# First aggregation of a graph kernel: ten of the 49 source ranges fetched by GpSimd, one PSUM bank rearranged

## The edit

In the first aggregation, too, GpSimd now computes row numbers for 14 candidate ranges of a block and fetches ten ranges (one or two of each group of seven) from `parts_table`; TensorE expands the other 39. For that the projection ahead of it also stores its rows to `parts_table` in DRAM. A group has three expansion steps instead of four, the pieces of the sort stand at other steps, and the row buffers are three instead of four. The row of the slot table is turned in the upper half of the bank of the counts, and the bank so freed holds the 256 node numbers that the destination one-hots are compared with; they were read from SBUF before.

```diff
-        self.row_ps = o.psum("row_ps", [P, 1024], BF16)
+        self.row_ps = self.count_ps[:, 256:512].bitcast(BF16)
...
-        fetched = [0 if sorting else 1 + g % 2 for g in range(NG)]
+        fetched = [1 + g % 2 for g in range(NG)]
...
-        bs, cut, banks, bufs = NG * ns, 10 if sorting else 8, 2 if sorting else 3, 4 if sorting else 3
+        bs, cut, banks, bufs, most = NG * ns, 8, 2 if sorting else 3, 3, (GU - min(fetched)) * P
...
+            def number_rows(b, h, n):
+                if n >= 2:
+                    wait_alone(pool, reduced, NG * (b - 1))
+                wait_alone(pool, s.slots_taken, b + 1)
+                units = k.slot_src[:, bass.ds(b, 1), :].rearrange("p b (g u) -> p (b g) u", u=GU)[:, :, GU - FETCHED:GU]
+                pool.tensor_tensor(row_no[:], units, k.first_row[:], ALU.add).then_inc(rows_numbered, 1)
+                wait_alone(pool, rows_numbered, b + 1)
+                pool.tensor_copy(index[h][:], row_no[:]).then_inc(index_made, 1)
+
+            def fetch(b, h, n):
+                if sorting:
+                    number_rows(b, h, n)
+                wait_alone(pool, index_made, b + 1)
+                for g in range(NG):
+                    if n >= 1:
+                        wait_alone(pool, reduced, NG * (b - 1) + g + 1)
+                    for f in range(fetched[g]):
+                        at = FETCHED - fetched[g] + f
+                        pool.indirect_dma_start(got[g][:, f, 0:PARTS * D], None, k.parts_table, bass.IndirectOffsetOnAxis(ap=index[h][:, g, at:at + 1], axis=0)).then_inc(got_landed[g], 16)
...
 # TensorE, first(b)
+                        if i in (1, 2, 4) and sorts(b, 1):
+                            s.scatter(pe, b + 1, n if n == MANY else n + 1, i // 2)
                         if i == 5 and sorts(b, 2):
                             s.count(pe, b + 2, n if n == MANY else n + 2)
-                        if i in (1, 3) and sorts(b, 1):
-                            s.scatter(pe, b + 1, n if n == MANY else n + 1, (i + 1) // 2)
-                        if i == 8 and sorts(b, 1):
+                        if i == 6 and sorts(b, 2):
+                            s.prefix(pe, b + 2, n if n == MANY else n + 2, 0)
+                        if i == 7 and sorts(b, 1):
                             s.turn(pe, b + 1, n if n == MANY else n + 1)
-                        if i == cut - 2 and n >= 1:
+                        if i == cut - 1 and n >= 1:
 # TensorE, second(b)
-                    if i in (cut, cut + 2, cut + 4):
-                        s.prefix(pe, c, m, (i - cut) // 2)
-                    if i == bs - 1:
-                        s.scatter(pe, c, m, 0)
+                    if i in (cut, cut + 2):
+                        s.prefix(pe, c, m, 1 + (i - cut) // 2)
...
 # VectorE, make_hot
-                same_number(dve, hot_d[hot], k.nodes_b[:] if sorting else nodes_ps[:, 0:SW // 2].bitcast(BF16), dst_of[h], g).then_inc(hot_d_made, 1)
+                same_number(dve, hot_d[hot], nodes_ps[:, 0:SW // 2].bitcast(BF16), dst_of[h], g).then_inc(hot_d_made, 1)
 # VectorE, first(b) and second(b)
+                if sorts(b, 1):
+                    s.slots(dve, b + 1, n if n == MANY else n + 1, PIECES - 1)
...
-                if sorts(b, 2):
-                    s.plane(dve, b + 2, h, m, 0)
...
-                    if g == 3 and sorts(b, 2):
-                        s.plane(dve, b + 2, h, m, 1)
-                    if g == 4 and sorts(b, 2):
+                    if g in (3, 4) and sorts(b, 2):
+                        s.plane(dve, b + 2, h, m, g - 3)
+                    if g == 5 and sorts(b, 2):
                         s.choose(dve, b + 2, m)
-                    if g == 5 and sorts(b, 2):
+                    if g == 6 and sorts(b, 2):
                         s.sum_chosen(dve, b + 2, m)
...
-                project(nc, k, "conv1_in", D, k.conv_w[0], feed_norm, False, None, keep_own(k.conv_b[0]), resident=True)
+                project(nc, k, "conv1_in", D, k.conv_w[0], feed_norm, False, k.parts_table, keep_own(k.conv_b[0]), resident=True)
```

More of the change, by code:

```diff
@@ L206, in dram @@
         return nc.dram_tensor(name, shape, dt).ap()
+    k.got_landed = several(NG, lambda name: ctx.enter_context(nc.semaphore(name)), "got_landed")
     k.ident = sb("ident", [P, P])
@@ L805, in conv @@
         cols = D1 if sorting else D
-        fetched = [0 if sorting else 1 + g % 2 for g in range(NG)]
+        fetched = [1 + g % 2 for g in range(NG)]
         steps = [[(u, min(u + 2, GU - n)) for u in range(0, GU - n, 2)] for n in fetched]
         ns = len(steps[0])
-        bs, cut, banks, bufs = NG * ns, 10 if sorting else 8, 2 if sorting else 3, 4 if sorting else 3
-        assert all(len(s) == ns for s in steps) and bs % banks == 0 and bs % bufs == 0
+        bs, cut, banks, bufs, most = NG * ns, 8, 2 if sorting else 3, 3, (GU - min(fetched)) * P
+        assert all(len(s) == ns for s in steps) and 2 * bs % banks == 0 and bs % bufs == 0
         s = Sorting(k, o) if sorting else None
-        slot_row, hot_t, hot_d = several(NG, o.tmp, "slot_row", [P, GU * P], BF16), pair(o.tmp, "hot_t", [P, 2, GU * P], BF16), pair(o.tmp, "hot_d", [P, GU, SW], BF16)
+        slot_row = [o.tmp(f"slot_row{g}", [P, (GU - n) * P], BF16) for g, n in enumerate(fetched)]
+        hot_t, hot_d = pair(o.tmp, "hot_t", [P, 2, most], BF16), pair(o.tmp, "hot_d", [P, GU, SW], BF16)
         rows = several(bufs, o.tmp, "rows", [P, 2, PARTS * D + 2], BF16)
@@ L819, in conv @@
         rows_ps, sums = several(banks, o.psum, "rows_ps", [P, 512]), pair(o.psum, "sums", [P, 512])
-        if not sorting:
-            got, index = [o.tmp(f"got{g}", [P, n, PARTS * D], BF16) for g, n in enumerate(fetched)], pair(o.tmp, "index", [P, NG * FETCHED], U32)
+        got, index = [o.tmp(f"got{g}", [P, n, PARTS * D + 2], BF16) for g, n in enumerate(fetched)], pair(o.tmp, "index", [P, NG, FETCHED], U32)
+        got_landed, done = k.got_landed, 0 if sorting else NB
+        index_made, rows_numbered = o.sems("index_made", "rows_numbered")
+        if sorting:
+            row_no = o.tmp("row_no", [P, NG, FETCHED])
+        else:
             row_of = o.tmp("row_of", [P, NB, NG, FETCHED])
-            got_landed = several(NG, o.sem, "got_landed")
-            rows_numbered, index_made, nodes_kept = o.sems("rows_numbered", "index_made", "nodes_kept")
-            nodes_ps = o.psum("nodes_ps", [P, 512])
+        nodes_kept, nodes_ps = o.sem("nodes_kept"), o.psum("nodes_ps", [P, 512])
         moved_ps = s.slot_ps[:, 256:512] if sorting else o.psum("moved_ps", [P, 512])[:, 256:512]
@@ L909, in _ @@
+            if sorting:
+                pool.wait_ge(begun, 2)
+            for b in range(2):
+                fetch(b, b, b)
+            with pool.Fori(1, NB // 2) as i:
+                for h in range(2):
+                    fetch(2 * i + h, h, MANY)
+            fetch(NB - 1, (NB - 1) % 2, MANY)
+            if not sorting:
                 pool.tensor_tensor(k.x[:], k.x[:], wide(k.conv_b[1][:], 1, [P, WINDOWS, D]), ALU.add)
@@ L935, in reduce @@
                 if i % ns == ns - 1 and fetched[g]:
-                    pe.wait_ge(got_landed[g], 16 * fetched[g] * (b + 1))
-                    here += [(GU - fetched[g] + f, got[g][:, f, :]) for f in range(fetched[g])]
+                    pe.wait_ge(got_landed[g], 16 * fetched[g] * (done + b + 1))
+                    here += [(GU - fetched[g] + f, got[g][:, f, 0:wide_cols]) for f in range(fetched[g])]
                 for u, row in here:
@@ L963, in first @@
                             reduce(b, h, n, i - 2)
+                        if i in (1, 2, 4) and sorts(b, 1):
+                            s.scatter(pe, b + 1, n if n == MANY else n + 1, i // 2)
                         if i == 5 and sorts(b, 2):
                             s.count(pe, b + 2, n if n == MANY else n + 2)
-                        if i in (1, 3) and sorts(b, 1):
-                            s.scatter(pe, b + 1, n if n == MANY else n + 1, (i + 1) // 2)
-                        if i == 8 and sorts(b, 1):
+                        if i == 6 and sorts(b, 2):
+                            s.prefix(pe, b + 2, n if n == MANY else n + 2, 0)
+                        if i == 7 and sorts(b, 1):
                             s.turn(pe, b + 1, n if n == MANY else n + 1)
-                        if i == cut - 2 and n >= 1:
+                        if i == cut - 1 and n >= 1:
                             move(b - 1, n if n == MANY else n - 1)
                 else:
-                    for j in range(1, PIECES):
+                    for j in range(PIECES):
                         if sorts(b, 1):
@@ L976, in first @@
                     s.count(pe, b + 2, n + 2)
+                    s.prefix(pe, b + 2, n + 2, 0)
                     if sorts(b, 1):
@@ L1003, in _, with copy_rows @@
             act.wait_ge(begun, 2)
-            def copy_rows(b, i):
+            def copy_rows(b, h, i):
```

(47 more changed lines are left out.)

4 lines of the change are left out of this document (2 added, 2 removed).

## The program it belongs to

```python
h = jnp.maximum(_layernorm(x), 0.0)            # x: 12500 nodes x 64
# two SAGE layers over 200000 edges (src, dst), dst sorted:
agg  = jax.ops.segment_sum(h[src], dst, num_segments=N)
cnt  = jax.ops.segment_sum(ones, dst, num_segments=N)
mean = agg / jnp.maximum(cnt, 1.0)[:, None]
h1   = relu(mean @ W1l.T + b1 + h @ W1r.T)
x    = x + (mean_of(h1) @ W2l.T + b2 + h1 @ W2r.T)
# then an edge MLP whose messages are averaged by source node:
h   = jnp.maximum(_layernorm(x), 0.0)
msg = relu(concat([h[src], h[dst], edge_attr]) @ W1 + b1) @ W2 + b2
out = x + segment_mean(msg, src)
```

## The kernel as it stood

| what | value |
|---|---|
| time, median of 3 runs | 4643.02 us (4630.84 to 4660.55) |
| the profiled execution: time / span | 4650.08 / 4648.3 us |
| TensorE busy | 3991.3 us (86%) |
| VectorE busy | 3912.1 us (84%) |
| ScalarE busy | 2044.6 us (44%) |
| GpSimd busy | 2116.9 us (46%) |
| mean DMA rate | 117 GB/s |

### Profiler output for the unedited kernel

How to read it: one execution, slowest core, us unless ns; L and a number is a source line. 1 busy time by engine, 2 the same in 40 slices (tenths; PEclk the granted TensorE clock), 3 DMA queues, 4 the chain that set the end, 5 groups by cost and what they waited for, 6 DMA issues and landing times. The chain is left out here.

```text
span 4648.3 us, 183709 instructions
## 1 busy us (share of the span) xinstructions
PE 3991.3 (86%) x71043; PEld 3800.9 (82%) x71043; DVE 3912.1 (84%) x6996; ACT 2044.6 (44%) x4806; POOL 2116.9 (46%) x2144
## 2 busy tenths in 40 slices
PE   0699999999998899999947888888888888888886
PEld 0688888888887899999946888888888888888886
DVE  4688888888886788888874898889898989898997
ACT  2466666666664566666623232223232323232332
POOL 0000000000000566666633777777777777777770
PEclk9899999999997899999966999999999999999999
DMA  2022222222221555554513555555555555555552
GB/s 61 30 71 70 70 70 70 69 69 69 68 68 48 155 117 116 118 117 116 118 23 116 162 166 169 162 159 170 165 168 157 165 161 171 159 173 160 169 147 60
DMA packets 429139, 542.43 MB, mean 117 GB/s; under 512 B 136727, under 2 KB 393935, under 8 KB 428452
## 3 DMA queue, kind: packets, MB, share of 16 engines
q1 hardware_dynamic: 359396, 457.21, 33.9%
q0 software_dynamic: 67840, 77.39, 7.1%
q10 hardware_dynamic: 1426, 0.35, 0.0%
HBM read 462.66 MB, written 72.01 MB: 115 GB/s over the span
## 5 line engine op out<-in xcount | busy, mean ns | idle before, releaser
L1283 POOL DMA_INDIRECT sorted_edges<-edge_rows,edge_index x1590 | 1554.9, 978 | 602.5 <-issue 464.4
L1008 ACT CAST conv_rows<-conv_rows_ps 128x384 bf16<-128x384 f32 (+1 forms) x2597 | 1164.8, 449 | 789.1 <-PE conv_rows_ps L923 780.6
L923 PE MATMUL conv_rows_ps<-parts,conv_hot_t 128*128 128x192 bf16 x9328 | 1201.1, 247 | 74.7 <-DVE conv_hot_t L1072 74.4
L940 PE MATMUL conv_sums<-conv_rows,conv_hot_d 128*128 128x193 bf16 (+1 forms) x9328 | 1203.4, 247 | 3.3 <-DMA conv_got<-parts_table,conv_index 3.3
L923 PEld LDWEIGHTS conv_rows_ps<-parts,conv_hot_t 128*128 128x128 bf16 x9328 | 781.5, 98 | 120.1 <-ACT conv_rows L1008 51.5
L940 PEld LDWEIGHTS conv_sums<-conv_rows,conv_hot_d 128*128 128x128 bf16 x9328 | 815.0, 98 | 4.6 <-DMA conv_got<-parts_table,conv_index 4.0
L1346 PE MATMUL edge_sums<-edge_parts,edge_hot 128*128 128x64 bf16 (+1 forms) x15582 | 574.6, 196 | 191.2 <-DVE acc L1508 172.0
L1346 PEld LDWEIGHTS edge_sums<-edge_parts,edge_hot 128*128 128x128 bf16 x15582 | 532.0, 99 | 208.6 <-DVE acc L1508 147.4
L887 POOL MEMSET acc<- 128x6500 f32 x2 | 11.0, 5514 | 1459.8 <-POOLq L448 1459.8
L901 POOL DMA_INDIRECT conv_got<-parts_table,conv_index x530 | 512.5, 967 | 286.8 <-ACT conv_index L1023 136.5
L1072 DVE TENSOR_SCALAR conv_hot_t<-conv_slot_row,node_of 128x896 bf16<-128x896 bf16 (+2 forms) x1484 | 582.2, 434 | 0.6 <-PE conv_rows_ps L923 0.5
(11 more groups left out here) (175 smaller groups left out, 4725.4 us busy)
## 6 DMA issues: line engine op xcount, KB each, us to landing
conv_slot_row<-slot_rows SPq DMA_DIRECT2D x371, 224.0 KB, 3.4
edge_slot_row<-slot_rows SPq DMA_DIRECT2D x371, 224.0 KB
edge_edges<-sorted_edges SPq DMA_DIRECT2D x371, 224.0 KB
edge_dst_row<-dst_rows SPq DMA_DIRECT2D x265, 192.0 KB
edge_attr<-in_edge_attr SPq DMA_DIRECT2D x260, 192.0 KB
conv_slot_row<-slot_rows SPq DMA_DIRECT2D x212, 192.0 KB
conv_slot_row<-slot_rows SPq DMA_DIRECT2D x159, 160.0 KB
sorted_edges<-edge_rows,edge_index POOLq DMA_INDIRECT x1590
```

Of the source, the lines that this page charges most:

```text
L923: mm = pe.matmul(rows_ps[i % banks][:, at:at + PARTS * D], hot_t[(h + g) % 2][:, v, u * P:(u + 1) * P], k.parts[:, 2 * (GU * g + u) + v].r ...
L940: mm = pe.matmul(sums[h][:, v * wide_cols:(v + 1) * wide_cols], hot_d[(h + g) % 2][:, u, v * P:(v + 1) * P], row, start=(i == 0 and u == 0 ...
L1008: act.copy(rows[i % bufs][:, 0:n, 0:PARTS * D], rows_ps[i % banks][:, 0:n * PARTS * D].rearrange("p (u d) -> p u d", u=n)).then_inc(copied, 1)
L1283: pool.indirect_dma_start(k.sorted, bass.IndirectOffsetOnAxis(ap=index[h][0:used, at:at + 1], axis=0), rows[j][0:used, t, :], None).then_i ...
```

## Timing with the edit

Run time went down by 2.2%.

The changed kernel took 4561.44 us, the median of 10 runs (4516.35 to 4615.24); the kernel before, run beside it, took 4652.72 us (10 runs, 4630.84 to 4682.07). By these medians it is 2.0% faster, 91 us. The ratio is 0.9778, with a 95% interval of 0.9734 to 0.9822: faster by 2.2%. It is taken over the executions within 1.5% of the fastest of their kernel, which leaves out three of the changed kernel's ten.

The account below looks back on a forecast made before the run. The prediction took TensorE to bound the first aggregation, VectorE following closely. It took 1.8 us by 53 blocks, 95 us, less 10 us for table stores and first fetches: 85 us, so 4558 us, between 4520 and 4612 us.

Parts of the forecast that it names:

- the block (21.7 us said): First aggregation: a block goes from 23.5 to 21.7 us, 1.8 us less, 95 us over 53 blocks.
- 1.7 us a block goes, all of it on the path: First aggregation, TensorE: 20 fewer expansion matmuls a block at 84 ns each save 1.7 us, all of it on the path.
- VectorE's shorter one-hots: First aggregation: source one-hots take 363 ns instead of 403 ns, 14 times a block, 0.6 us, leaving VectorE 20.3 us.
- The wait for the ranks: First aggregation: most of VectorE's 1.6 us wait a block for ranks that ScalarE copies should go.
- The idle time kept: First aggregation: TensorE keeps 1.2 us of idle time a block, giving 21.7 us a block.
- TensorE's work was said to be 20.5 us: First aggregation: TensorE needs 20.5 us a block after the removal of 20 expansion matmuls.
- The table and the start: Projection's table stores and the first fetches, for which nothing is ready: an estimated 10 us lost together.
- The rival: First aggregation: VectorE's sort comparisons slow GpSimd's fetches to 2.4 us, TensorE waits, 4710 us; slower by over 1%: 0.07.

## Afterwards

### Why the prediction was right, and which step of it was not

The prediction said 4558 us, 85 us under the 4643 us then measured, and the kernel took 4561 us, 91 us under the 4653 us measured beside it. The gain comes from 1.79 us less in each of 53 blocks of the first aggregation (23.54 to 21.75 us, by the starts of one operation in both traces). The direction, the size and the block (21.7 us said) hold. One step on the way does not, and part of the close number is luck.

**The main cause.** The change makes the two engines that pace each other lighter together: TensorE from 22.2 to 20.3 us of work a block, by 20 expansion matmuls that fetched rows don't need, and VectorE from 20.94 to 20.14 us, mostly by shorter source one-hots. With both loads put back into the changed kernel the block went from 21.75 to 22.83 us, which is 1.08 of the 1.79 us, the part of the gain that these two loads are shown to make. With the matmuls alone it went to 22.71 us, with VectorE's 0.8 us alone to 22.28 us.

**The step that failed: "1.7 us a block goes, all of it on the path".** The prediction priced 20 matmuls at 84 ns and counted them in full. Doing 20 matmuls again in the changed kernel raised TensorE's work by 1.5 us, but the block by only 0.96 us. With VectorE's work at its old level they are worth still less, 0.55 us (22.83 to 22.28 us). Part of a matmul's time fell into waits for VectorE that TensorE has in every block: 0.33 us of it into the wait for the sort's slot comparisons, 0.40 us a block in the changed kernel and 0.07 us with the matmuls back. The sum came out right because terms that the prediction did not count into the block's time filled the gap: VectorE's shorter one-hots, which it had seen only as load taken off VectorE, worth up to 0.53 us once the matmuls are gone, and 0.58 us a block that the runs leave unassigned, between the kernel before in the new order (23.41 us) and the changed kernel with both loads put back (22.83 us). Of the second, 0.44 us are TensorE's waits for VectorE, above all the one for the slot comparisons. It may be the 21 steps in place of 28 with fewer copies by ScalarE, or where matmuls and sort stand among the steps; neither was tried by itself, and this part of the cause stays open.

**The wait for the ranks.** The prediction said that most of VectorE's 1.6 us a block for the ranks should go. It went to zero in the trace. But the order alone, put into the kernel before, gave 0.13 us a block, and 10 us over the whole first aggregation (1217.2 to 1206.9 us). That kernel's whole time doesn't measure it, as its edit also made the second aggregation 45 us longer. VectorE then waited for TensorE's sums and expansions instead, 92.5 us in 900 us where it had been 28.6 us. The idle time was slack that moved.

**The idle time kept.** The prediction kept 1.2 us a block for TensorE; it was 21.75 - 20.31 = 1.44 us, hardly other than the 1.35 us before. That was no measured term but an allowance. TensorE's work was said to be 20.5 us and read 20.31 us. The two misses, 0.24 and 0.19 us, nearly cancel, and that is luck.

**The table and the start.** An estimated 10 us; the first block's sums came 2.8 us later than before, so this term was too large, and no row had stood behind it. By luck it offset a loss elsewhere: in the two profiled executions the rest of the kernel, where the prediction expected no change, lost 6 us.

**GpSimd.** The fetches took 1.04 us each in the changed kernel, near the 0.97 us that the prediction took over from the second aggregation. The rival, 2.4 us a fetch, a figure without a row behind it, and 4710 us in all, did not come. Even with the node numbers read from SBUF a fetch took 1.19 us, and that kernel took 4557 us. So the bank freed in PSUM bought 0.16 us a block at most, and the gain doesn't rest on it.

**Has the limit moved?** With 14 ranges fetched TensorE's work fell by 0.51 us more, but the block by 0.27 us only. The whole time, 4582 us, is within the scatter of the changed kernel's and doesn't resolve that. The two engines' works, 20.3 and 20.1 us, are equal to within 1%, and taking from TensorE's alone no longer pays in full.

### What to carry to other kernels

Where two engines hand double-buffered tiles to each other and have nearly equal work, the block is longer than either's work (here by 1.4 us), and taking time from one of them gives only a part of it: 0.55 us of 1.3 us here while the other was at its old load, 0.96 us of 1.5 us once that was lighter too. It also depends on where in the order the time stands. Price such a change by both engines' work, and count an idle time that a reordering removes as a gain only if the engine that it frees is the one that the other waits for. To find what a change is worth, put back the removed work inside the changed kernel, with the order of everything else untouched, and look at the time of a block in the trace: 52 unchanged blocks took 799.2 to 801.5 us in nine traces, 0.3%, where whole times scattered by 1%. Then look at the other stages too: an edit meant for one stage here made another 45 us longer, and the whole time alone read as no effect.

### What the runs showed of the hardware that was not expected

**A comparison slows down with the shape of its read.** The 128x896 bf16 comparison with one scalar took 445 ns on a flat row and 673 ns on seven overlapping rows of 128 with a flat output. The Trainium skill ("VectorE: DVE Perf Modes", section "What auto-detection actually checks") says that the mode which uses both ports wants the outermost dimensions of source and destination both even or equal; 7 beside 896 is neither. By that rule, the trace agrees: the operation lost one doubling. From the page's two and four elements a cycle at 0.96 GHz (an estimate, 467 and 233 ns for 896 columns) the difference would be 233 ns; it was 228 ns. The rows also overlapped, and no run separates that from their number.

**A whole stage can run its matmuls at little more than half pace.** Three of the ten traces show it in the projection ahead of the first aggregation, which no experiment touches. The f32 matmuls of that stage between 125 and 150 us, first in the changed kernel, then in the one with 20 matmuls put back, groups by line:

```profile
L532 PE MATMUL conv_in_rows_ps<-conv_w,conv_in_h_t 64*128 64x128 f32 x129 | 17.1, 280 | 0.0
```
```profile
L532 PE MATMUL conv_in_rows_ps<-conv_w,conv_in_h_t 64*128 64x128 f32 x73 | 17.8, 431 | 0.0
```

The counts show the pace: 73 matmuls where 129 fitted. The windows of both traces grant a clock of 1.00 from 120 to 140 us, so that column did not show it, and TensorE had no matmul between 80 and 120 us in either. The first block's sums came at 261.4 us instead of 232.1 us. So 29 us of that profiled execution (4630.18 us, the slowest of its four) have nothing to do with the matmuls put back, and this is one more reason to go by the time of a block.
